# A two-layer graph network on one core: the copy of the transposed h1 out of PSUM goes from VectorE to ScalarE

## The edit

VectorE no longer copies the transposed h1 at the end of its tick. ScalarE does it: in ticks near no DST tile between its first pass and its second, and where tile s or s+1 is DST between the second pass and what follows. The waits and the semaphore signalled are the same; only the engine and the place in the order differ.

```diff
@@ ScalarE's tick
                     act.copy(UT[:], PS[1][:, 0:GR]).then_inc(ut_done, 1)
+                def transposed():
+                    n = number(s - 5)
+                    act.wait_ge(t_done, n + 1)
+                    if n >= 2:
+                        act.wait_ge(u_done, n - 1)
+                    act.copy(flat(HT[n % 2]), PS[0][:, 0:GR]).then_inc(ht_done, 1)
+
+                full = is_kind(s, DST) or is_kind(s + 1, DST)
                 if is_kind(s + 1, DST):
                     hidden(2, -1)
+                if is_kind(s - 5, DENSE) and not full:
+                    transposed()
 
                 if exists(s - 2):
                     act.wait_ge(g_done, t.at(lambda q: q + 1, 2))
...
                     ins.then_inc(n_done, 1)
 
+                if is_kind(s - 5, DENSE) and full:
+                    transposed()
 
                 if is_kind(s, SRC):
@@ VectorE's tick
                     dve.tensor_tensor(flat(Y[n % 2]), PS[2][:, 0:GR], flat(Z[(s - 7) % 4]), ALU.add).then_inc(y_done, 1)
 
-                if is_kind(s - 6, DENSE):
-                    n = number(s - 6)
-                    dve.wait_ge(t_done, t.at(lambda q: number(q) + 1, 6))
-                    if n >= 2:
-                        dve.wait_ge(u_done, t.at(lambda q: number(q) - 1, 6))
-                    dve.tensor_copy(flat(HT[n % 2]), PS[0][:, 0:GR]).then_inc(ht_done, 1)
                 update_vector(dve, t)
```

## The computation

```python
# layer 0
h = relu(layernorm(x))
u = segment_sum(h[src], dst) + segment_sum(e, dst)
out = relu(u @ W1 + b1) @ W2 + b2 + h          # W1 128x512, W2 512x128
x = x + layernorm(out) * gamma + beta
# layer 1
h = relu(layernorm(x))
messages = silu(concat([h[src], e]) @ mw1 + mb1)
agg = segment_sum(messages, dst)
x = x + h + silu(concat([h, agg]) @ uw1 + ub1) @ uw2 + ub2
```

## Where the time went without the edit

| | us |
|---|---|
| median of 3 executions | 1224.28 (1223.41 to 1225.9) |
| profiled execution, its own time | 1226.35 |
| span of the profile | 1224.4 |
| VectorE (DVE) busy | 977.6 (80%) |
| TensorE (PE) busy | 889.3 (73%) |
| ScalarE (ACT) busy | 875.8 (72%) |
| GpSimd (POOL) busy | 800.3 (65%) |
| the copy, L1277 on DVE | 56 of 1.08 |

### One profiled run, no edit

How to read it: one execution, slowest core, us unless ns; L and a number is a source line. 1 busy time by engine, 2 the same in 40 slices (tenths; PEclk the granted TensorE clock), 3 DMA queues, 4 the chain that set the end, 5 groups by cost and what they waited for, 6 DMA issues and landing times. The chain is left out here.

```text
span 1224.4 us, 16448 instructions
## 1 busy us (share of the span) xinstructions
PE 889.3 (73%) x4673; PEld 619.0 (51%) x4673; DVE 977.6 (80%) x2748; ACT 875.8 (72%) x1976; POOL 800.3 (65%) x893
## 2 busy tenths in 40 slices
PE   1123455467457999999999895668999987999990
PEld 1122233244334666766666564335666654677760
DVE  3568878888899878999999989999999988345440
ACT  0457887887898877889978888889999985321210
POOL 2788788788873766887887784258887400057775
PEclk9856777766877999999999997679999988999995
DMA  4388767756875744545665456596899632577830
GB/s 120 75 131 180 168 150 185 204 147 169 239 197 147 201 115 122 170 140 162 188 176 162 138 141 191 150 283 173 247 276 266 195 96 90 203 232 230 265 113 31
DMA packets 84608, 210.35 MB, mean 172 GB/s; under 512 B 20979, under 2 KB 27659, under 8 KB 84514
## 3 DMA queue, kind: packets, MB, share of 16 engines
q1 hardware_dynamic: 53602, 151.21, 37.2%
q0 software_dynamic: 30912, 58.05, 25.2%
HBM read 105.95 MB, written 71.03 MB: 145 GB/s over the span
## 5 line engine op out<-in xcount | busy, mean ns | idle before, releaser
L917 ACT ACTIVATE work<-x_in,minus_mean_rstd,rstd 128x128 f32<-128x128 f32 x588 | 235.1, 483 | 97.4 <-DVE minus_mean_rstd L1193 97.1
L828 POOL DMA_INDIRECT x_in<-in_x,gather_index x196 | 214.7, 1095 | 65.4 <-issue 65.4
L996 ACT ACTIVATE h<-x,minus_mean_rstd,rstd 128x128 f32<-128x128 f32 x588 | 234.6, 484 | 0.0
L944 ACT ACTIVATE work<-work,minus_mean_rstd,rstd 128x128 f32<-128x128 f32 x588 | 234.5, 483 | 0.0
L263 DVE BATCH_NORM_STATS2 stats<-x_in 128x6 f32<-128x256 f32 x336 | 141.0, 423 | 64.7 <-DMA x_in<-in_x,gather_index 64.7
L1084 PE MATMUL ps<-ident,h 128*128 128x128 f32 x392 | 64.7, 315 | 139.7 <-ACT h L996 139.3
L1116 PE MATMUL ps<-h1T,UW 128*128 128x512 f32 x224 | 119.3, 663 | 54.6 <-DVE h1T L1277 54.6
L834 POOL DMA_DIRECT2D x_in<-beta_rows x84 | 83.9, 1058 | 106.4 <-ACT work L917 106.2
L263 DVE BATCH_NORM_STATS2 stats<-work 128x6 f32<-128x256 f32 x336 | 140.6, 419 | 0.0
L854 POOL DMA_INDIRECT slot_of_node_scratch<-map_value,map_index x98 | 116.3, 1186 | 28.0 <-issue 28.0
L870 POOL DMA_INDIRECT map_value<-slot_of_node_scratch,map_index x98 | 112.3, 1146 | 32.2 <-issue 32.2
(11 more groups left out here) (111 smaller groups left out, 1879.5 us busy)
## 6 DMA issues: line engine op xcount, KB each, us to landing
x_in<-beta_rows POOLq DMA_DIRECT2D x84, 448.0 KB, 4.4
x_in<-in_x SPq DMA_DIRECT2D x56, 448.0 KB, 6.5
out<-y SPq DMA_DIRECT2D x56, 448.0 KB
key_row<-in_keys SPq DMA_DIRECT2D x28, 448.0 KB, 6.6
e_in<-in_e SPq DMA_DIRECT2D x14, 448.0 KB, 5.5
v_scratch<-v SPq DMA_DIRECT2D x14, 448.0 KB, 8.9
edge_part_scratch<-hidden SPq DMA_DIRECT2D x14, 448.0 KB, 7.6
h_src_scratch<-h SPq DMA_DIRECT2D x14, 448.0 KB, 7.1
```

The costliest lines, as they stand in the source:

```text
L828: pool.indirect_dma_start(out=X[(s + 3) % 8][:, u, :], out_offset=None, in_=x, in_offset=bass.IndirectOffsetOnAxis(ap=IX[n % 2][:, u:u + 1 ...
L917: ins = act.activation(W[s % 4][:, u, :], X[s % 8][:, u, :], ACT.Relu, bias=nb[:, 0, u:u + 1], scale=rs[:, 0, u:u + 1])
L944: ins = act.activation(W[(s - 2) % 4][:, u, :], W[(s - 2) % 4][:, u, :], ACT.Identity, bias=nb[:, 1, u:u + 1], scale=rs[:, 1, u:u + 1])
L996: ins = act.activation(H1[q % 2][:, u, :], Z[q % 4][:, u, :], ACT.Relu, bias=nb[:, 2, u:u + 1], scale=rs[:, 2, u:u + 1])
```

## A guess before measuring

GpSimd was taken to pace the alternating edge and dense tiles, ScalarE the message stage, VectorE dense work alone. Terms of 0, +12.6 and about -8 us summed to +4.6 us, giving 1229 us, range 1216 to 1240.

## On the chip

Run time went up by 0.99%.

The kernel with the change takes 1237.4 us (median of 4 executions, 1236.71 to 1237.94), against 1225.09 us for the kernel before in the same comparison: a ratio of 1.0099 with a 95% interval of 1.008 to 1.0118. It is 12.3 us slower. The forecast was 1229 us, in a range of 1216 to 1240.

The account below looks back on a forecast made before the run.

Parts of the forecast that it names:

- The message stage: Message stage: ScalarE has no gap, so one added copy of about 0.9 us in each of 14 ticks costs +12.6 us.
- The alternation with DST tiles: Alternating edge and dense tiles: GpSimd sets the pace and ScalarE has room for the copy; 0 for these 56 ticks.
- The credit for dense work alone: Gap and about six ticks after the last destination tile: VectorE has the longer tick; its relief gives about -8 us.
- The rival that VectorE paces the alternating stage: Alternating stage: VectorE's copy shortens 28 pairs by about 0.6 us each (-17 us), near 1212 us; faster by over 0.2%: 0.27.

## Looking back

### Why the forecast of "slower" was right, and which of its terms were wrong

The kernel went from 1225.1 to 1237.4 us, 12.3 us slower, where 4.6 us had been forecast. The main cause is that ScalarE, which received the copy, paces the message stage (+9.0 us), and that near DST tiles the copy was put where TensorE waits for it (+8.3 us). With the copy moved in the message stage alone the kernel took 1231.9 us (a ratio of 1.0065 to the kernel before), with it moved near DST tiles alone 1236.5 us (1.0087), and with it moved for the rest of the tiles alone 1217.4 us (0.9926).

That the direction came out right was in part luck. When ScalarE made all 56 copies, but near DST tiles too ahead of its second pass, the loss near DST tiles was gone and the other effects stayed. That kernel is the nearest to what the forecast reasoned with, and it took 1226.4 us against 1226.9 for the kernel before (ratio 1.0, 0.9988 to 1.0012): not slower. What made the measured kernel slower is the part that the forecast put at nothing.

In what follows, tick n is the time from the start of ScalarE's first pass for tile n to that for tile n + 1.

**The message stage (forecast +12.6 us: right mechanism, a little too large).** The forecast said that ScalarE has no idle time there, that a copy costs it 0.8 to 0.9 us in each of 14 ticks, and that VectorE's relief is of no use. Ticks 67 to 80 went from 138.7 to 147.7 us: +9.0 us. With the copy moved for these tiles alone, the ticks were 11.36 us. With VectorE's copy kept and one unused copy added on ScalarE, they were 11.40 us and the kernel 0.5% slower. With no copy anywhere, the ticks at their shortest were 10.56 us, ScalarE's seven-fold passes and three single operations back to back. So 10.56 + 0.80 = 11.36 us is ScalarE's work and nothing else. The term was too large because a copy holds ScalarE 0.80 us, not 0.9, because the ticks 73 to 79 had taken 10.76 us before, 0.20 more than ScalarE's work, so that only 0.60 us could be lost in each (the forecast had read these ticks as having no gap), and because 13 ticks are full message ticks, not 14. The ticks 66 and 80 beside them, which hold one of the two message operations each, take the whole stage to +8.6 us.

**The alternation with DST tiles (forecast 0 for all 56 alternating ticks: wrong).** The forecast said that GpSimd's indirect transfers pace this stage and hide what ScalarE and TensorE do. For the steady pairs that is close: from tick 40 to 56 they took 201.5 us before and 203.1 after, and without any copy 204.5, so VectorE's work was not what set their pace. That GpSimd sets it fits the trace: from 500 to 600 us it was busy 81.4 us and issuing for 17.4 more before, 79.0 and 18.9 after. No run took work off GpSimd, so this is not shown by a change. But the term was carried over from there to ticks that GpSimd does not pace. From 420 to 470 us, the rows by stretch show, before the change and then after, with PE, PEld, DVE, ACT and POOL in order:

```profile
420.00:470.00 50.00, 48.90 (x295) 35.73 (x295) 37.23 (x109) 41.08 (x91) 33.05 (x40) 1.00 0.41 99
```

```profile
420.00:470.00 50.00, 45.49 (x273) 32.81 (x272) 30.49 (x93) 39.80 (x85) 31.30 (x38) 1.00 0.40 96
```

TensorE was busy 48.9 of 50 us before, at the full granted clock (1.00): it paced. GpSimd was busy 33 and waited for ScalarE for 8.2 us. After, it is busy 45.5. The timeline shows the hole. ScalarE and then TensorE, after the change:

```profile
454.94 2.79 ACT L954 ACTIVATE work<-work,minus_mean_rstd,rstd 128x128 f32<-128x128 f32 x7
457.63 0.89 ACT L943 COPY h1T<-ps 128x896 f32<-128x896 f32 x1
460.38 1.01 ACT L991 ACTIVATE silu<-ps,UB 128x896 f32<-128x896 f32 x1 [1.86 <-PE ps L1128]
```

```profile
455.09 1.77 PE L1045 MATMUL ps<-uT,W 128*128 128x512 f32 x4
458.57 1.77 PE L1128 MATMUL ps<-h1T,UW 128*128 128x512 f32 x4 [1.71 <-ACT h1T L943]
```

The transposes were done at about 455.1 us, but the copy stands behind the second pass (454.94 to 457.7), so TensorE idles 1.71 us before L1128, and ScalarE then idles 1.86 us for L1128. With VectorE's copy the product with UW1 had followed the product before it without a gap:

```profile
454.40 1.77 PE L1033 MATMUL ps<-uT,W 128*128 128x512 f32 x4
456.01 1.67 PE L1116 MATMUL ps<-h1T,UW 128*128 128x512 f32 x4
```

Such a tick (33 and 35) grew from 11.54 to 13.50 us. In the steady pairs the wait of ScalarE for VectorE's chain, 18.2 us between 560 and 720 us before, disappears, and waits for TensorE take its place (17.0 us, as uT 8.3, silu 5.7, hidden 3.0, against 5.8 before), so they end at about the pace that they had. In all, ticks 32 to 61 lost 8.3 us. That it is the place and not the 0.8 us was shown by one change: with the copy ahead of the second pass these ticks take 365.3 us (before 366.2, after 374.5). The 8.3 us went from the ticks at both ends (tick 32 to 40 and 56 to 61); the steady pairs stayed at 202.9 us.

**The credit for dense work alone (forecast -8 us in about ten ticks: about half of it, and mostly in another place).** The forecast said that VectorE has the longer tick in dense work alone, and it put the credit in the gap and in the ticks after the last DST tile. That mechanism holds: with no copy anywhere, ticks 60 to 65 took 9.0 to 9.1 us, where before they took 9.0 to 10.8. The place does not: there the full change shows -0.2 us (ticks 61 to 67). With the copy moved only for the tiles outside the two losing parts they show -3.0 us, of which 1 to 2 us also appear in kernels that differ from the kernel before only from tick 66 on. One thing that the forecast left out: from tick 61 to 64 the tile at the copy's stage is still alternately DST and DENSE, so only every second of these ticks has a copy to move. The larger credit, -3.9 us with the full change and -4.4 us for those tiles alone, lies behind tick 83, where the last dense tiles drain and ScalarE is idle for 4 us in each tick. The forecast did not name this stretch. Moved for all the tiles outside the two losing parts, and for these alone, the copy was worth 9.5 us (1226.9 to 1217.4), about the size that was forecast; within the full change less of it is seen. Before, the chain there ran through VectorE in series, Y and then h1T, and ScalarE waited:

```profile
1037.85 1.07 DVE L1270 TENSOR_TENSOR y<-ps,x 128x896 f32<-128x896 f32 x1
1038.84 1.08 DVE L1277 COPY h1T<-ps 128x896 f32<-128x896 f32 x1
1039.97 1.77 PE L1116 MATMUL ps<-h1T,UW 128*128 128x512 f32 x4 [1.33 <-DVE h1T L1277]
```

After, the copy on ScalarE runs beside Y on VectorE:

```profile
1040.89 1.08 DVE L1282 TENSOR_TENSOR y<-ps,x 128x896 f32<-128x896 f32 x1
1041.28 0.91 ACT L943 COPY h1T<-ps 128x896 f32<-128x896 f32 x1 [1.12 <-issue]
1042.23 1.77 PE L1128 MATMUL ps<-h1T,UW 128*128 128x512 f32 x4 [1.04 <-ACT h1T L943]
```

**The sum.** +9.0 near the messages, +8.3 near DST tiles, -3.9 at the end and -2.6 in the other stretches make the 10.7 us between the two profiles (rounded); of the -2.6, 2.2 stand before tick 32, where kernels that are alike differ by up to 3.7. The medians differ by 12.3. The forecast had the mechanism of its largest term right. It was low because the 8.3 us near DST tiles were set at zero.

**The rival that VectorE paces the alternating stage (forecast at 1212 us)** did not occur: VectorE's busy time from 500 to 600 us fell from 96.4 to 80.7 us, and the steady pairs became 0.8% longer. Part of that busy time had been a stall. Between 560 and 720 us six operations of VectorE's chain (21 elements, 0.17 us at the median) took 18.5 us in all, and each ended 0.05 us after GpSimd's addition L840. After the change there is none: VectorE is idle more and stalls less. One of the six, and the addition that it ended with:

```profile
660.14 3.42 DVE L1190 SCALAR_TENSOR_TENSOR chain<-chain 128x21 f32<-128x21 f32 x1
...
661.02 2.49 POOL L840 TENSOR_TENSOR x_h<-x,h 128x896 f32<-128x896 f32 x1
```

The Trainium skill, page "SBUF — State Buffer", section "SBUF: two separate sides", says that a VectorE operation in a two-port mode, or one with two SBUF inputs against a GpSimd operation that reads SBUF, and a GpSimd operation exclude each other from a shared pair of ports for a whole instruction, and that the one that starts first blocks the other. By that rule, the trace agrees on the ends: L1190 ends at 663.56, L840 at 663.51. It does not agree on the order: by the recorded starts VectorE was first here, by 0.88 us, and in five of the six, and yet it was VectorE that stood. What held it before L840's own start no run here tells.

### What to carry to other kernels

Moving 1 us from a busier engine to a less busy one is priced stage by stage: here the receiving engine was at 72% over the whole span and at 97.5% in the stage that decided. A high busy share of the engine that is relieved is no promise, since leaving the copy out altogether shortened neither of the two stages in which VectorE was at 96 and 97%. And the place in the receiving engine's order counts as much as the time: behind a pass of 2.8 us the copy cost 8.3 us near DST tiles, ahead of it nothing (365.3 us for these ticks, 366.2 before the change). And a forecast whose direction is right may owe it to a term that it set at zero: only the kernel with the copy in the better place showed that the reasons given add up to no loss.

### What the runs showed of the hardware that was not expected

ScalarE's instructions overlap: each of them starts about 0.1 us before the one ahead of it ends, so a copy of 128x896 from PSUM lasts 0.89 us and holds the engine for 0.80. In the message stage after the change the same instructions are recorded as longer (1.03 us for the copy, 2.93 for a pass of seven) while their starts stay as far apart as before (2.70 us for a pass, 0.78 to 0.79 for a copy). The growth is gradual: while ScalarE runs on without a gap, the pass is recorded at 2.79 us in tick 66, 2.85 in tick 70 and 2.98 in tick 80, and at 2.79 again in tick 81, after ScalarE had waited. In the kernel before it grows to 2.83 us by tick 72 and is back at 2.79 in tick 73, once the small waits for silu begin. What records it so, no run here tells; the rate did not change. ScalarE's busy time, 919.6 against 875.8 us, is the 56 copies of about 0.8 us and not this growth, since the overlapping parts are counted once. The distance between starts is the figure to reckon with.
